# A 3x3 convolution with group norm: one matmul over the rows of two images for the 128-wide outputs

### What is the reference?

```
x: (32, 192, 56, 56) f32; weight: (192, 192*9); bias: (192,)
g = x grouped in 32 groups of 6 channels
n = (g - mean(g)) / sqrt(var(g) + 1e-5)
out = x + conv3x3(n, weight, stride 1, pad 1) + bias
```

### What does the change do?

A and B become one unit. For the 128-wide outputs one matmul takes the rows of both images (448 or 336 columns instead of 224 or 168), and each of the two chains has a bank of its own, X and Y. ScalarE copies a chain of both images at a time instead of two chains of one image; the number and the size of its copies stay. The units of VectorE's work are now PAIRED (both images) and SINGLE (R): `halve`, `rows` and `add_x` handle A and B in one instruction each, and SINGLE's rows come after the transform of B. The first product of a step waits for both images; only in the very first one is image A's half issued before the wait for B.

```diff
-        prod = sb("prod", [P, 3, STAGES, CHAINS, MAXT * W])
-        rest = sb("rest", [P, 3, CHAINS, MAXT * W])
-        part = sb("part", [P, 2, MAXT, OUT, W])
+        prod = sb("prod", [P, STAGES, CHAINS, 2 * MAXT * W])
+        prod_r = sb("prod_r", [P, STAGES, CHAINS, MAXT * W])
+        rest = sb("rest", [P, CHAINS, 2 * MAXT * W])
+        rest_r = sb("rest_r", [P, CHAINS, MAXT * W])
+        part = sb("part", [P, 2 * MAXT, OUT, W])
 
...
+            def terms(stage, chain, couts, parts, stacks):
+                s = CHAINS * stage + chain
+                for kx in range(KX):
+                    yield ua[:, 0, s, kx, couts], parts(s, 0, kx)
+                    yield ua[:, 1, s, kx, couts], parts(s, 0, kx)
+                    yield ua[:, 0, s, kx, couts], parts(s, 1, kx)
+                for kx in range(KX):
+                    yield ur[:, s, kx, couts], stacks(s, 0, kx)
+                yield ul[:, s, couts], stacks(s, 0, KX - 1)
+                yield us[:, s, couts], stacks(s, 1, 0)
+            def paired(stage, chain, j, images, start):
 
                 n, kp = TILES[j], j % 2
-                images = (t,) if t != R else (0, 1)
-                couts = slice(0, P) if t != R else slice(P, CH)
+                to = ps[:, chain, images.start * n * W:images.stop * n * W]
+                for i, (lhs, rows_) in enumerate(terms(
+                        stage, chain, slice(0, P),
+                        lambda s, part, kx: va[:, kp, images, part, 0:n, s, kx:kx + W],
+                        lambda s, which, kx: st[:, kp, images, which, 0:n, s, kx:kx + W])):
+                    mm = nc.tensor.matmul(to, lhs, rows_, start=(start and i == 0), stop=(i == TERMS - 1),
+                                          skip_group_check=not (start and stage == 0 and images.start == 0))
+                return mm
+            def single(stage, j):
+                n, kp = TILES[j], j % 2
                 for chain in range(CHAINS):
-                    s = CHAINS * stage + chain
-                    def parts(i, part, kx):
-                        return va[:, kp, i, part, 0:n, s, kx:kx + W]
-                    def stacks(i, which, kx):
-                        return st[:, kp, i, which, 0:n, s, kx:kx + W]
-                    terms = []
-                    for kx in range(KX):
-                        terms += [(ua[:, 0, s, kx, couts], parts, 0, kx),
-                                  (ua[:, 1, s, kx, couts], parts, 0, kx),
-                                  (ua[:, 0, s, kx, couts], parts, 1, kx)]
-                    terms += [(ur[:, s, kx, couts], stacks, 0, kx) for kx in range(KX)]
-                    terms += [(ul[:, s, couts], stacks, 0, KX - 1), (us[:, s, couts], stacks, 1, 0)]
-                    for i_term, (lhs, tile_of, which, kx) in enumerate(terms):
-                        for i in images:
-                            at = slice(0, P) if t != R else slice(i * REST, (i + 1) * REST)
-                            mm = nc.tensor.matmul(ps[at, CHAINS * t + chain, 0:n * W], lhs, tile_of(i, which, kx),
-                                                  start=(stage == 0 and i_term == 0),
-                                                  stop=(i_term == len(terms) - 1), skip_group_check=stage > 0)
-                mm.then_inc(products, 1)
+                    sides = [terms(stage, chain, slice(P, CH),
+                                   lambda s, part, kx, i=i: va[:, kp, i, part, 0:n, s, kx:kx + W],
+                                   lambda s, which, kx, i=i: st[:, kp, i, which, 0:n, s, kx:kx + W]) for i in (0, 1)]
+                    for i_term, both in enumerate(zip(*sides)):
+                        for i, (lhs, rows_) in enumerate(both):
+                            mm = nc.tensor.matmul(ps[i * REST:(i + 1) * REST, R_BANK + chain, 0:n * W], lhs, rows_,
+                                                  start=(stage == 0 and i_term == 0), stop=(i_term == TERMS - 1),
+                                                  skip_group_check=stage > 0)
+                return mm
...
-                        for t in (A, B, R):
-                            if stage == 0 and t != R:
-                                pe.wait_ge(low_ready[t], k + 1)
-                                pe.wait_ge(stacked[j % 2][t], STACK_INC * (2 * n + j // 2 + 1))
-                            if (j, stage, t) == (2, 0, B) and not last:
-                                pe.wait_ge(summed, SUMS * (n + 1) + 7)
-                                average(0)
-                            if (j, stage, t) == (2, 1, R) and not last:
-                                pe.wait_ge(spread_ready, n + 2)
-                                average(1)
-                            if k == 0 and t == A:
-                                pe.wait_ge(weights_ready, stage + 1)
-                            pe.wait_ge(copied[t], STAGES * k + stage + 1)
-                            stage_of_products(stage, t, j)
+                        if stage == 0:
+                            pe.wait_ge(low_ready[A], k + 1)
+                            pe.wait_ge(stacked[j % 2][0], STACK_INC * (2 * n + j // 2 + 1))
+                            if k:
+                                pe.wait_ge(low_ready[B], k + 1)
+                                pe.wait_ge(stacked[j % 2][1], STACK_INC * (2 * n + j // 2 + 1))
+                        if k == 0:
+                            pe.wait_ge(weights_ready, stage + 1)
+                        pe.wait_ge(copied[AB_X], STAGES * k + stage + 1)
+                        if k == 0 and stage == 0:
+                            paired(stage, AB_X, j, slice(0, 1), True)
+                            pe.wait_ge(low_ready[B], k + 1)
+                            pe.wait_ge(stacked[j % 2][1], STACK_INC)
+                            paired(stage, AB_X, j, slice(1, 2), False).then_inc(products, 1)
+                        else:
+                            paired(stage, AB_X, j, slice(0, 2), stage == 0).then_inc(products, 1)
+                        if (j, stage) == (2, 0) and not last:
+                            pe.wait_ge(summed, SUMS * (n + 1) + 7)
+                            average(0)
+                        pe.wait_ge(copied[AB_Y], STAGES * k + stage + 1)
+                        paired(stage, AB_Y, j, slice(0, 2), stage == 0).then_inc(products, 1)
+                        if (j, stage) == (2, 1) and not last:
+                            pe.wait_ge(spread_ready, n + 2)
+                            average(1)
+                        pe.wait_ge(copied[R], STAGES * k + stage + 1)
+                        single(stage, j).then_inc(products, 1)
...
-            def copy_stage(stage, k, t, j):
-                n, c = TILES[j] * W, t // 2
-                act.wait_ge(products, STEP_PRODUCTS * k + 3 * stage + t + 1)
+            def copy_stage(stage, k, slot, j):
+                n = TILES[j] * W
+                act.wait_ge(products, STEP_PRODUCTS * k + 3 * stage + slot + 1)
                 if stage == 0:
-                    act.wait_ge(halved, 3 * k + t + 1)
+                    act.wait_ge(halved, 2 * k + slot // 2 + 1)
                 else:
-                    act.wait_ge(rowed[t], k + 1)
-                nc.scalar.mul(prod[:, t, stage, :, 0:n], ps[:, CHAINS * t:CHAINS * (t + 1), 0:n], unscale[:, c:c + 1])\
-                  .then_inc(copied[t], 1)
+                    act.wait_ge(rowed[slot // 2], k + 1)
+                if slot != R:
+                    nc.scalar.mul(prod[:, stage, slot, 0:2 * n], ps[:, slot, 0:2 * n], unscale[:, 0:1])\
+                      .then_inc(copied[slot], 1)
+                else:
+                    nc.scalar.mul(prod_r[:, stage, :, 0:n], ps[:, R_BANK:R_BANK + CHAINS, 0:n], unscale[:, 1:2])\
+                      .then_inc(copied[R], 1)
...
-            def halve(k, t, j):
-                n = TILES[j] * W
-                dve.wait_ge(copied[t], STAGES * k + 3)
-                nc.vector.scalar_tensor_tensor(rest[:, t, :, 0:n], prod[:, t, 0, :, 0:n], 2.0, prod[:, t, 1, :, 0:n],
-                                               ALU.mult, ALU.subtract).then_inc(halved, 1)
-            def rows(k, t, j):
-                n = TILES[j]
-                dve.wait_ge(copied[t], STAGES * k + 4)
-                dve.wait_ge(halved, 3 * k + t + 4)
-                if t == R:
-                    dve.wait_ge(finished[A], k + 1)
-                tiles = lambda src: src[:, 0:n * W].rearrange("p (t c) -> p t c", c=W)
-                plus1, minus2 = (tiles(prod[:, t, 1, c]) for c in (0, 1))
-                plus0, minus5 = (tiles(prod[:, t, 2, c]) for c in (0, 1))
-                minus1, plus2 = (tiles(rest[:, t, c]) for c in (0, 1))
-                to = part[:, t % 2, 0:n]
+            def finals(unit, j):
+                return (prod, rest, 2 * TILES[j]) if unit == PAIRED else (prod_r, rest_r, TILES[j])
+            def halve(k, unit, j):
+                held, half, tiles = finals(unit, j)
```

(109 more changed lines are left out.)

### What did one profiled run look like?

The page is one execution under the profiler, slowest core; times in us unless marked ns, Lnnn a source line. Parts: engine busy times, 40 slices in busy tenths (PEclk is TensorE's granted clock), DMA queues, the critical chain, the costliest instruction groups (busy, mean ns, idle before and its releaser), DMA issues.

```text
span 1541.8 us, 49923 instructions
## 1 busy us (share of the span) xinstructions
PE 1480.2 (96%) x21776; PEld 1396.7 (91%) x21776; DVE 1369.0 (89%) x2804; ACT 900.8 (58%) x1362; POOL 0.2 (0%) x4
## 2 busy tenths in 40 slices
PE   1599999999999999999999999999999999999998
PEld 1499999999999999999999999999999999999997
DVE  7998989989898998989998898998989898898995
ACT  6275573936657385564846657384564846557442
POOL 0000000000000000000000000000000000000000
PEclk9999999999999999999999999999999999999999
DMA  6364736638375474736738375474826638374442
GB/s 179 74 198 124 211 100 183 191 84 254 92 212 136 121 215 123 218 93 201 183 85 245 94 209 137 129 217 113 239 73 201 181 85 244 96 217 128 130 102 92
DMA packets 77914, 239.28 MB, mean 155 GB/s; under 512 B 13696, under 2 KB 13824, under 8 KB 71552
## 3 DMA queue, kind: packets, MB, share of 16 engines
q1 hardware_dynamic: 77696, 236.10, 55.0%
HBM read 79.17 MB, written 77.07 MB: 101 GB/s over the span
## 4 chain that ended last, share of the span: by engine, by line
PE 61%; DVE 19%; DMA 8%; ACT 7%; issue 4%; SPq 0%; ACTq 0%; DVEq 0%
PE ps L341 59%; DMA xt<-x 7%; DVE va L618 3%; DVE xt L652 2%; ACT unread L410 2%; DVE diff L579 2%; DVE v L605 2%; ACT va L463 2%; PE ps L313 1%; DVE vr L618 1%; ACT unread L394 1%; DVE v L608 1%; DMA out<-xt 1%; DVE rest L626 1%; DVE v L610 1%
## 5 line engine op out<-in xcount | busy, mean ns | idle before, releaser
L341 PE MATMUL ps<-va,ua 128*128 128x224 f16 (+3 forms) x13824 | 1096.1, 249 | 22.9 <-DVE va L618 16.7
L341 PEld LDWEIGHTS ps<-va,ua 128*128 128x128 f16 (+1 forms) x13824 | 882.4, 102 | 95.1 <-issue 36.2
L475 ACT ACTIVATE prod<-ps,unscale 128x448 f32<-128x448 f32 (+1 forms) x576 | 329.9, 584 | 492.6 <-PE ps L341 491.1
L341 PE MATMUL ps<-st,ur 128*128 128x224 f16 (+3 forms) x4608 | 488.1, 248 | 0.4 <-issue 0.4
L341 PEld LDWEIGHTS ps<-st,ur 128*128 128x128 f16 (+1 forms) x4608 | 313.0, 102 | 3.7 <-issue 0.6
L618 DVE SCALAR_TENSOR_TENSOR va<-v,rstd,va 128x1008 f16<-128x1008 f32 (+1 forms) x128 | 185.0, 1446 | 136.1 <-ACT va L463 136.0
L341 PE MATMUL ps<-st,us 128*128 128x224 f16 (+3 forms) x1536 | 286.4, 247 | 0.0
L341 PE MATMUL ps<-st,ul 128*128 128x224 f16 (+3 forms) x1536 | 285.9, 247 | 0.0
L652 DVE SCALAR_TENSOR_TENSOR xt<-part,biases,xt 128x896 f32<-128x896 f32 (+1 forms) x192 | 198.2, 1033 | 0.1
L463 ACT ACTIVATE va<-v,rstd 128x1008 f16<-128x1008 f32 (+1 forms) x128 | 162.9, 1273 | 43.0 <-DVE v L610 42.8
L579 DVE TENSOR_TENSOR diff<-xt 128x896 f32<-128x896 f32 (+1 forms) x192 | 186.4, 971 | 0.2
(11 more groups left out here) (69 smaller groups left out, 572.5 us busy)
## 6 DMA issues: line engine op xcount, KB each, us to landing
xt<-x SPq DMA_DIRECT2D x32, 1568.0 KB, 10.7
st<-vr SPq DMA_DIRECT2D x192, 174.0 KB, 4.0
out<-xt SPq DMA_DIRECT2D x64, 448.0 KB, 5.6
xt<-x SPq DMA_DIRECT2D x32, 784.0 KB, 16.2
st<-vr SPq DMA_DIRECT2D x192, 130.5 KB, 2.4
out<-xt SPq DMA_DIRECT2D x64, 336.0 KB, 3.2
out<-xt SPq DMA_DIRECT2D x64, 224.0 KB, 3.2
st<-vr SPq DMA_DIRECT2D x64, 173.9 KB, 4.5
```

Source lines behind the costliest of these rows:

```text
L341: mm = nc.tensor.matmul(ps[at, CHAINS * t + chain, 0:n * W], lhs, tile_of(i, which, kx), start=(stage == 0 and i_term == 0), stop=(i_term ...
L475: nc.scalar.mul(prod[:, t, stage, :, 0:n], ps[:, CHAINS * t:CHAINS * (t + 1), 0:n], unscale[:, c:c + 1])\
```

### How fast was the old version?

| | |
|---|---|
| median of 3 runs | 1545.76 us (1544.26 to 1546.04) |
| the profiled execution's own time | 1543.59 us |
| its span | 1541.8 us, granted clock 0.997 |
| TensorE matmul (PE) busy | 1480.2 us, 96%, 21776 instructions |
| weight loads (PEld) busy | 1396.7 us, 91%, 21776 instructions |
| VectorE (DVE) busy | 1369.0 us, 89%, 2804 instructions |
| ScalarE (ACT) busy | 900.8 us, 58%, 1362 instructions |
| share of the ended-last chain | PE 61%, DVE 19%, DMA 8%, ACT 7% |

### What did the forecast say?

The prediction took TensorE, 96% busy, to bound the steady part. Joined matmuls -20 us, +5 us at ScalarE's sums and +1.5 us at the start gave -13.5 us, so about 1531 us, range 1514 to 1548.

### What happened to the run time?

The edit cost 1.4% of the run time.

The kernel after takes 1565.28 us (median, 1564.64 to 1571.37) against 1545.9 us before: ratio 1.0135, 95% interval 1.0119 to 1.0151. It is slower, by about 20 us. The profiled execution's span is 1563.1 us, against 1541.8.

A forecast was written before the change was run, and what follows sets the result against it.

The forecast's parts named there:

- mostly off the path: VectorE issues six instructions fewer per step but has waits of its own, so its work was counted as mostly not limiting.
- way to a slower time: Image B's low part and the single unit's later rows hold TensorE at half of 64 step starts: 48 us, giving 1566.
- The joined matmuls: 20 us: In TensorE's products, joining 5376 pairs of matmuls saves their fixed cost: between 16 and 28 us, taken as 20 us.
- 0.9 us of slack: Where the first paired product waits for image B's low part, ending 844.6 us; TensorE is ready at 845.5, so no loss.
- 5 us given back at ScalarE's sums: Second step of a pair: TensorE stalls behind ScalarE copies held by the next images' sums; this doesn't shorten, 5 us lost.
- 1.5 us more at the start: At the kernel's start one chain instead of two covers the wait for image B, 2.1 us before: 1.5 us more.
- The clock: TensorE's matmul columns were costed at the granted full clock of 2.4 GHz: 93.3 ns for 224 columns, 70 for 168.

### Why the prediction of a faster kernel was wrong

The prediction was 1531 us, faster; the kernel took 1565.28 us. The main cause is the new order of VectorE's instructions. VectorE's "halves" (one instruction per unit on TensorE's results) of images A and B became one instruction, and it was put behind the low part of image B; the rows of the single unit R were put behind the transform of image B. The kernel before with nothing but this order went from 1543.85 to 1572.12 us, 28 us more. The rest of the change takes about 8 us back (ratios to the kernel before of 1.0135 for the kernel after and 1.0188 for the kernel before in the late order), and 20 us of loss remain.

With the joined matmuls kept, the rows early again and the paired halves ahead of the low part of B, the kernel took 1530.98 us; with the halves alone moved 1541.15 us, with the rows alone 1555.84 us. Of these 34 us the halves are 24 to 25 and the rows 9 to 10. This is more than the 28 us. Two things fit, which no run separated: the halves of both images now stand ahead of the low part, where before only image A's did, and five falls of TensorE's granted clock go with them, where the kernel before in the late order has one.

Point by point:

- **VectorE is "mostly off the path".** This is the step that failed. It was argued from fewer instructions, and from VectorE's having waits of its own. VectorE did get 25 us less work and is idle for 14% of the span, yet what it does just before it is waited for is on the path. VectorE waits for ScalarE's high part of image B, ScalarE then waits for VectorE's transform of R, and once per pair TensorE waits for ScalarE's spreads (from the sums of squares of the next pair's images, which TensorE averages in its third step): 18.2 us between 90 and 1530 us, 1.4 us before. Before, half of the paired halves ran while VectorE waited for the high part. After, all of them (0.77 us in a step of three tiles) ran behind it, between that wait and the next transform. The stretch from the low part to ScalarE's next high part went from 5.21 to 5.56 us, and to 4.80 us with the paired halves ahead of it.
- **The late rows of the single unit.** They stood in the prediction only inside its way to a slower time. They hold ScalarE's copy of that unit (20.0 us of waits in 15 waits, none before), and the stretch from ScalarE's sum over R to its high part of image B grew from 4.43 to 5.07 us. The sum itself starts at 36.94 us of a pair instead of 36.53. The late rows alone don't explain that: with the rows alone put back it starts at 36.81 us, with the halves alone moved at 36.77, with both at 35.85.
- **The joined matmuls: 20 us.** The mechanism was right, the size wasn't. A joined matmul is 1.4 ns shorter than two, not 3.7 ns (20 us over 5376 pairs): 196.4 ns for 448 columns against 2 x 98.9 ns. TensorE's clean pace (a pair's time if every chain took the lower quartile of its kind) gained 0.54 us per pair, 8.6 us in all. Most of the 5 to 6 ns that one matmul takes beyond its columns at 2.4 GHz goes with the columns: from 336 to 448 columns it is 0.44 ns a column, not 0.417. The prediction saw this slope (0.43) and then leaned the other way. The Trainium skill, "TensorE: Matmul & The Clock Gate", section "Wait — 56ns, not 53.3ns?", gives about 2.5 ns of fixed cost per matmul. By that figure an estimate is 13 us here; the rows show 1.4 ns.
- **The wait for both images at a step's start, 0.9 us of slack.** This nearly held: the start of the third step, the tightest, was late by 0.10 us on average, and no other step start by more than 0.05 us. The prediction's strongest way to a slower time was that image B's low part and the later rows hold half of all step starts. It named the right instructions of VectorE, but the wrong victim: the time went at the spreads and at copies of the second step. That its sum came to 1566 us, close to the time measured, is chance.
- **5 us given back at ScalarE's sums.** This was a term for TensorE stalling in the second step behind the sums of the next images. The direction was right, and it was far too small: what a pair takes beyond the clean pace grew by 2.16 us, 1.13 at the spreads, 0.60 at other chains of the second step, 0.52 by the clock, less 0.1 of small ones. The reason given, that this stretch doesn't shorten with the matmuls, was not what cost: with the joined matmuls and the rows and halves early the excess is 2.37 us, before 2.53. With each of ScalarE's reads of an image for the sums cut to 256 of 3136 elements (the mean and the spread are then not those of the data), the kernel before took 1534.12 us and the kernel after 1522.10 us: with ScalarE's sums short, the late order costs nothing that shows.
- **1.5 us more at the start.** The wait for image B grew by about that, from 2.02 to 3.65 us. Still the first pair got shorter, from 101.8 to 99.9 us counted from the first product: the wait for the first copy fell from 2.53 to 1.51 us, and two falls of the granted clock to 0.50 in the kernel before, at some 1.6 us each, have gone. The kernels with the joined matmuls show no such fall in their first pair, those without them (the kernel before, with the late order, with short sums) show both.
- **The clock.** The prediction took it as constant. In 5 of 14 pairs the granted clock fell to 0.50 (1.2 GHz) after the wait for the spreads (1.05 to 1.52 us in these pairs) and the small averages behind it, and the chains of the single unit and the first one after them took about 1.6 us more together. That makes 0.5 us per pair, a second cost of the same wait. The Trainium skill, the same page, section "What's actually happening", has the clock gate follow how busy the engine has been. The trace agrees in that each of the five falls stands behind such a wait; but in four other pairs waits of 1.44 to 1.52 us had none, so the wait's length alone doesn't decide. In the kernel with the halves and rows early the mean granted clock is 0.999, against 0.994.

That the kernel with the rows and halves early takes the very 1531 us of the prediction is chance: the joined matmul was worth less than said, and the first pair and an order of the halves that is better than before's a little more. So its gain of 12.9 us (ratio 0.9916, 0.9896 to 0.9935) isn't that of the joined matmuls alone. In the same late order they and the rest of the change are worth about 8 us, and with short sums 12.0 us, of which 2.5 us lie in the first pair.

What stays open: why a column takes 0.44 ns, why a wait of 1.5 us is followed by a lower clock in some pairs and not in others, and which part of the 0.41 us by which the sum over R starts later is the loads' and which ScalarE's own queue. No run separated these.

### What carries over to other kernels?

When two instructions of an engine that runs them in the program's order are joined, ask where the first of them ran: if it filled a wait, the joined one must stand ahead of that wait too, or its whole length moves to the side where others wait for the engine. Idle time of 10% on an engine says nothing on an instruction between its last wait and the next thing that it must deliver; follow one whole loop of the engines (here low part, transform, high part, spreads, averaging) before calling it off the path. And read the cost of a matmul from two column counts: the slope can't be saved by joining, only the intercept.

### What did the runs show of the hardware?

- One matmul takes 74.3 ns at 168 columns, 98.9 at 224, 147.1 at 336 and 196.4 at 448 (rows of 56 elements, f16, full granted clock), with its weights loaded behind the one before. A quarter fewer weight loads (PEld 91% busy before, 64% after) made the columns no faster.
- Waits of 1.05 to 1.52 us between products, with only eight matmuls of 2 columns behind them, were followed in 5 of 14 pairs by a fall of the granted clock to 0.50, at a cost of about 1.6 us each time. Waits of the same length (1.44 to 1.52 us) in four other pairs were not, nor was one of 3.65 us in the first pair, where the kernel before has falls behind 2.02 and 2.53 us. In the kernels with the halves early, where the wait for the spreads was 4.6 us in all or less instead of 18.2, none of the 14 pairs shows it.
